# Own, edge and sink tiles of a unit mixed into two key tiles

## The edit

In a unit with p of 4 or more the own tile, the edge tile and the sinks stand in two key tiles instead of three. The "far" tile holds keys 64 to 127 of the edge tile and keys 0 to 63 of the own tile. The other tile depends on the query: for queries 0 to 63 of each head it is "low" (sinks and keys 0 to 63 of the edge tile), for queries 64 to 127 "high" (keys 64 to 127 of the own tile and sinks), each a product of 4 x 64 = 256 columns. ScalarE stores the keys (kf, now 2560 columns a head) so that each mixed tile is one run of columns, with some keys stored twice. VectorE copies the values into three mixed tiles for each p. The masks follow. The space comes from moving buffers, so that three output weight tiles (wob 5 to 7) and the first feed-forward weights (wbf) load after other buffers come free.

```diff
+def key_at(pos):
+    if pos % 2 == 0:
+        return 1536 + 64 * pos
+    p = (pos - 1) // 2
+    return 384 * (7 - p) if p >= 4 else 384 * (3 - p) + 192
...
-                [(own - 3, 4), (own - 2, 5)], [(own - 1, 8), (0, 9)]]
+                [(own - 3, 4), (own - 2, 5)], [(own - 1, 8)]]
...
+             R0 + 4096 * c if c < 5 else R5 + 4096 * (c - 5) if c < 8 else R2 + 4096 * (c - 8)) for c in range(16)]
+    v_far = A("v_far", [128, 2048], BF16, R0 + 20480)
+    v_low = A("v_low", [128, 2048], BF16, R0 + 24576)
+    v_high = A("v_high", [128, 2048], BF16, R0 + 28672)
...
+        for c in range(5):
             g.dma_start(out=wob[c].ap(), in_=wo[c, :, :]).then_inc(d_wo, 16)
         for h in range(12, 16):
             load_wq(h)
+        for c in range(5, 8):
+            g.wait_ge(*wq_used(7 + c))
+            g.dma_start(out=wob[c].ap(), in_=wo[c, :, :]).then_inc(d_wo, 16)
         for w in range(192):
-            if w < 4:
-                g.wait_ge(*wq_used(12 + w))
+            if w == 0:
+                g.wait_ge(*wq_used(15))
+            elif w < 5:
+                g.wait_ge(p_y, 32)
             elif w < NRING:
-                g.wait_ge(p_y, 32)
+                g.wait_ge(p_c, 56)
             else:
                 g.wait_ge(*w_used(w - NRING))
...
+            if ORD[s] >= 4 and g == 0:
+                at = kv * 2560 + key_at(2 * ORD[s] + 1)
+                t.matmul(SB[k % 2][:, 0:512], kf.ap()[:, at + 256:at + 384],
+                         qyh.ap()[:, s * 2048 + kv * 512:s * 2048 + (kv + 1) * 512],
+                         start=True, stop=True, skip_group_check=True)
+                t.matmul(_ap(ps_t, 1024 * (k % 2) + 512, [[4096, 128], [128, 4], [1, 64]]), kf.ap()[:, at + 128:at + 256],
+                         _ap(qyh, s * 2048 + kv * 512, [[16384, 128], [128, 4], [1, 64]]),
+                         start=True, stop=True, skip_group_check=True)
+                t.matmul(_ap(ps_t, 1024 * (k % 2) + 576, [[4096, 128], [128, 4], [1, 64]]),
+                         kf.ap()[:, at + 64:at + 192],
+                         _ap(qyh, s * 2048 + kv * 512 + 64, [[16384, 128], [128, 4], [1, 64]]),
+                         start=True, stop=True, skip_group_check=True).then_inc(p_s, 1)
+                return
             for j, (pos, _) in enumerate(groups_of(ORD[s])[g]):
-                at = kv * 2048 + tile_of(pos) * 128
+                at = kv * 2560 + key_at(pos)
...
+                t.wait_ge(v_mix, 8 - ORD[s])
+                at = (7 - ORD[s]) * 512 + kv * 128
+                t.matmul(YB[u % 2], v_far.ap()[:, at:at + 128], pt[u % 2].ap()[:, 3072:3584],
+                         start=True, stop=False, skip_group_check=True)
+                t.matmul(_ap(ps_t, 512 * (4 + u % 2), [[4096, 128], [128, 4], [1, 64]]),
+                         v_low.ap()[:, at:at + 128], _ap(pt[u % 2], 3584, [[4608, 128], [128, 4], [1, 64]]),
+                         start=False, stop=False, skip_group_check=True)
+                t.matmul(_ap(ps_t, 512 * (4 + u % 2) + 64, [[4096, 128], [128, 4], [1, 64]]),
+                         v_high.ap()[:, at:at + 128], _ap(pt[u % 2], 3648, [[4608, 128], [128, 4], [1, 64]]),
+                         start=False, stop=False, skip_group_check=True)
+                return
+            tiles = groups_of(ORD[s])[g]
+            for j, (pos, b) in enumerate(tiles):
                 at = tile_of(pos) * 512 + kv * 128
                 mm = t.matmul(YB[u % 2], vt.ap()[:, at:at + 128], pt[u % 2].ap()[:, b * 512:(b + 1) * 512],
-                              start=(g == 0 and j == 0), stop=(g == n - 1 and j == 1), skip_group_check=True)
+                              start=(g == 0 and j == 0), stop=(g == n - 1 and j == len(tiles) - 1),
+                              skip_group_check=True)
...
+        def mixtures(i):
+            own, edge = [512 * tile_of(pos) for pos, _ in groups_of(7 - i)[0]]
+            sink = 512 * tile_of(0)
+            to = slice(512 * i, 512 * (i + 1))
+            v.tensor_copy(v_far.ap()[0:64, to], vt.ap()[64:128, edge:edge + 512])
+            v.tensor_copy(v_far.ap()[64:128, to], vt.ap()[0:64, own:own + 512])
+            v.tensor_copy(v_low.ap()[0:64, to], vt.ap()[0:64, sink:sink + 512])
+            v.tensor_copy(v_low.ap()[64:128, to], vt.ap()[0:64, edge:edge + 512])
+            v.tensor_copy(v_high.ap()[0:64, to], vt.ap()[64:128, own:own + 512])
+            v.tensor_copy(v_high.ap()[64:128, to], vt.ap()[0:64, sink:sink + 512]).then_inc(v_mix, 1)
+        v.wait_ge(p_k1, I1["k", 3, 3] + 1)
+        v.wait_ge(a_k1, I1["v", 15, 0] + 1)
+        for i in range(4):
+            mixtures(i)
...
+                add(u, 2, 512, acc[:, 0:512], acc[:, 512:1024])
             elif p >= 4:
-                add(u, 2, 1024, acc[:, 0:1024], w[:, 4096:5120])
-                add(u, 3, 512, acc[:, 0:512], acc[:, 512:1024])
+                add(u, 3, 512, acc[:, 0:512], w[:, 4096:4608])
...
-                a.copy(kf.ap()[:, x * 2048 + y * 512:x * 2048 + (y + 1) * 512], bk).then_inc(a_k1, 1)
+                at = x * 2560
+                if y < 2:
+                    own = _ap(kf, at + 768 * y, [[10240, 128], [384, 2], [1, 128]])
+                    again = _ap(kf, at + 768 * y + 320, [[10240, 128], [384, 2], [1, 64]])
+                    a.copy(own, _ap(ps_t, 512 * (i % 8) + 128, [[4096, 128], [256, 2], [1, 128]]))
+                    a.copy(again, _ap(ps_t, 512 * (i % 8) + 128, [[4096, 128], [256, 2], [1, 64]]))
+                    for j in (0, 2):
+                        to = at + key_at(2 * ORD[4 * y + j] + 1)
+                        ac = a.copy(kf.ap()[:, to:to + 128], bk[:, 128 * j:128 * (j + 1)])
+                else:
+                    if y == 2:
+                        a.copy(_ap(kf, at + 128, [[10240, 128], [384, 4], [1, 64]]),
+                               _ap(ps_t, 512 * (i % 8), [[4096, 128], [0, 4], [1, 64]]))
+                    ac = a.copy(kf.ap()[:, at + 512 * y + 512:at + 512 * y + 1024], bk)
+                ac.then_inc(a_k1, 1)
...
-                a.activation(pt[u % 2].ap()[:, 4096:4608], SB[k % 2][:, 0:512], AF.Exp, scale=SCALE)
-                a.activation(pt[u % 2].ap()[0:SINK, 4608:5120], SB[k % 2][0:SINK, 512:1024], AF.Exp,
-                             scale=SCALE).then_inc(a_e, 1)
+                a.activation(pt[u % 2].ap()[:, 4096:4608], SB[k % 2][:, 0:512], AF.Exp, scale=SCALE).then_inc(a_e, 1)
...
-    first = edge if par == 1 else edge & (k >= SINK)
-    return np.ascontiguousarray(np.concatenate([diag, edge, valid, first], axis=1).astype(BF))
+    far = np.where(k < 64, k + 64 > q, k - 64 <= q)
+    low = (k < SINK) | ((k >= 64) & (k - 64 > q))
+    low_first = low if par == 1 else (k < SINK) | ((k - 64 >= SINK) & (k - 64 > q))
+    high = ((k < 64) & (k + 64 <= q)) | ((k >= 64) & (k - 64 < SINK))
+    near = np.where(q < 64, low, high)
+    near_first = np.where(q < 64, low_first, high)
+    return np.ascontiguousarray(np.concatenate([diag, valid, far, near, near_first], axis=1).astype(BF))
```

More of the change, by code:

```diff
@@ L140, in build_nc @@
     wd = nc.dram_tensor("wd_pe", [64, 128, 2048], F32, kind="ExternalInput").ap()
-    mk = nc.dram_tensor("masks", [128, 512], BF16, kind="ExternalInput").ap()
+    mk = nc.dram_tensor("masks", [128, 640], BF16, kind="ExternalInput").ap()
     id16 = nc.dram_tensor("ident16", [128, 128], BF16, kind="ExternalInput").ap()
@@ L147, in build_nc @@
     BASE = nc.lookup_mloc(_probe).addr + 32
-    nc.alloc_sbuf_tensor("manual_region", [128, 208672], mybir.dt.uint8)
+    nc.alloc_sbuf_tensor("manual_region", [128, 211200], mybir.dt.uint8)
     def A(name, shape, dtype, offset):
         return nc.alloc_sbuf_tensor_at(name, shape, dtype, offset=BASE + offset)
-    R0, R1, R2, R3, R4, R5, R6, R7 = 0, 32768, 65536, 98304, 131072, 163840, 180224, 207872
+    R0, R1, R2, R3, R4, R5, R6, R7 = 0, 32768, 65536, 98304, 131072, 167936, 184320, 208896
     h1oth = A("h1oth", [128, 16384], BF16, R0)
@@ L157, in build_nc @@
     xt = ([A(f"xt{i}", [128, 2048], F32, R2 + 8192 * i) for i in range(3)]
-          + [A(f"xt{3 + i}", [128, 2048], F32, R6 + 10240 * i) for i in range(2)])
+          + [A(f"xt{3 + i}", [128, 2048], F32, R6 + 9216 * i) for i in range(2)])
     h1t = [A(f"h1t{i}", [128, 2048], BF16, R2 + 24576 + 4096 * i) for i in range(2)]
@@ L161, in build_nc @@
     wkb = A("wkb", [128, 8192], BF16, R3 + 16384)
-    kf = A("kf", [128, 8192], BF16, R4)
-    vt = A("vt", [128, 8192], BF16, R4 + 16384)
+    kf = A("kf", [128, 10240], BF16, R4)
+    vt = A("vt", [128, 8192], BF16, R4 + 20480)
     wqr = [A(f"wqr{i}", [128, 2048], BF16, R5 + 4096 * i) for i in range(4)]
     qyh = A("qyh", [128, 16384], BF16, R3)
[L167 to L170, removed]
+    wob = [A(f"wob{c}", [128, 2048], BF16,
+             R0 + 4096 * c if c < 5 else R5 + 4096 * (c - 5) if c < 8 else R2 + 4096 * (c - 8)) for c in range(16)]
+    v_far = A("v_far", [128, 2048], BF16, R0 + 20480)
```

(39 more changed lines are left out.)

## The computation

```python
causal = j <= i
band = j >= i - (WINDOW - 1)          # WINDOW = 1024
mask = (causal & band) | (j < SINK)   # SINK = 4
att = softmax(where(mask, q @ k.T * scale, -inf))
x = x + layernorm((att @ v) @ Wo.T)
x = x + layernorm((silu(gate) * up) @ Wd.T)   # gate, up from layernorm(x)
```

## Baseline

| | before |
|---|---|
| median of 3 runs | 1843.26 us (1843.16 to 1843.27) |
| profiled execution: time | 1843.33 us |
| its span, slowest core (others from 1838.8) | 1841.8 us |
| TensorE busy | 1798.3 us (98%) |
| VectorE busy | 470.6 us (26%) |
| ScalarE busy | 387.0 us (21%) |
| chain that ended last | TensorE 95%, VectorE 2%, DMA 2% |
| score products, line 392 | 240 of 512 columns |
| value products, line 408 | 240 of 512 columns |

### Profiler output for the unedited kernel

How to read it: one execution, slowest core, us unless ns; L and a number is a source line. 1 busy time by engine, 2 the same in 40 slices (tenths; PEclk the granted TensorE clock), 3 DMA queues, 4 the chain that set the end, 5 groups by cost and what they waited for, 6 DMA issues and landing times.

```text
span 1841.8 us, 22222 instructions; the slowest of 8 cores (1838.8 to 1841.8 us)
## 1 busy us (share of the span) xinstructions
PE 1798.3 (98%) x8576; PEld 824.4 (45%) x8576; DVE 470.6 (26%) x686; ACT 387.0 (21%) x574; POOL 124.8 (7%) x240
## 2 busy tenths in 40 slices
PE   3999999999999999999999999999999999999997
PEld 2544444444444444444444444444444444444443
DVE  4620455466621100211101112101101211101257
ACT  2432777756420000000000000000000000000014
POOL 0000110000000000000000000000000000000000
PEclk9999999999999999999999999999999999999999
DMA  9731783324664555454554555455555454554547
GB/s 239 218 50 27 123 126 47 60 65 128 160 114 70 79 82 74 75 80 69 79 82 69 79 82 74 74 75 75 79 82 75 74 80 69 79 81 69 81 83 249
DMA packets 42006, 169.38 MB, mean 92 GB/s; under 512 B 4784, under 2 KB 4912, under 8 KB 37424
## 3 DMA queue, kind: packets, MB, share of 16 engines
q0 software_dynamic: 33408, 121.65, 44.2%
q1 hardware_dynamic: 8496, 46.30, 8.1%
HBM read 274.89 MB, written 14.68 MB: 157 GB/s over the span
## 4 chain that ended last, share of the span: by engine, by line
PE 95%; DVE 2%; DMA 2%; issue 1%; ACT 1%; POOL 0%; DVEq 0%; ACTq 0%; POOLq 0%; SPq 0%
PE ps L476 48%; PE ps L505 23%; PE ps L441 5%; PE ps L430 5%; PE ps L366 3%; PE ps L357 3%; PE ps L392 3%; PE ps L408 3%; PE ps L372 1%; DMA wvb<-wv_pe 1%; PE ps L349 1%; DVE bn L556 1%; DMA xt<-x_tiles 1%; PE ps L418 0%; DMA wbf<-wd_pe 0%
## 5 line engine op out<-in xcount | busy, mean ns | idle before, releaser
L476 PE MATMUL ps<-qyh,wbf 128*128 128x512 bf16 x4096 | 885.0, 379 | 0.0
L476 PEld LDWEIGHTS ps<-qyh,wbf 128*128 128x128 bf16 x4096 | 400.7, 98 | 482.8
L505 PE MATMUL ps<-wbf,a_sb 128*128 128x512 bf16 x2048 | 442.8, 379 | 1.0 <-DMA wbf<-wd_pe 1.0
L836 ACT ACTIVATE silu<-ps 128x512 f32<-128x512 f32 x128 | 76.3, 597 | 1118.5 <-PE ps L476 1118.5
L505 PEld LDWEIGHTS ps<-wbf,a_sb 128*128 128x128 bf16 x2048 | 200.3, 98 | 242.9 <-issue 1.5
L680 DVE TENSOR_TENSOR a_sb<-silu,ps 128x512 bf16<-128x512 f32 x128 | 87.9, 687 | 784.8 <-PE ps L476 784.3
L335 POOL DMA_DIRECT2D wbf<-wgu_pe x128 | 67.5, 528 | 962.6 <-PE ps L476 632.7
L695 DVE TENSOR_TENSOR out_tm<-out_tm,ps 128x512 f32<-128x512 f32 x96 | 65.6, 684 | 217.7 <-PE ps L505 217.5
L441 PE MATMUL ps<-wob,qyh 128*128 128x512 bf16 x512 | 119.1, 379 | 1.0 <-DVE qyh L624 1.0
L430 PE MATMUL ps<-h1own,wqr 128*128 128x512 bf16 x384 | 113.9, 379 | 2.3 <-ACT zi L803 1.9
L774 ACT ACTIVATE pt<-ps 128x1024 bf16<-128x1024 f32 x104 | 106.5, 1024 | 24.8 <-PE ps L392 16.5
(11 more groups left out here) (64 smaller groups left out, 723.5 us busy)
## 6 DMA issues: line engine op xcount, KB each, us to landing
wbf<-wgu_pe POOLq DMA_DIRECT2D x128, 512.0 KB, 6.4
wbf<-wd_pe POOLq DMA_DIRECT2D x64, 512.0 KB, 6.3
xt<-x_tiles SPq DMA_DIRECT2D x15, 1024.0 KB, 10.1
wqr<-wq_pe POOLq DMA_DIRECT2D x16, 512.0 KB, 6.5
wob<-wo_t POOLq DMA_DIRECT2D x16, 512.0 KB, 20.3
xo<-x_tiles SPq DMA_DIRECT2D x8, 1024.0 KB, 7.8
x_out<-out_tm SPq DMA_DIRECT2D x14, 512.0 KB, 5.6
x2s<-row SPq DMA_DIRECT2D x6, 1024.0 KB, 9.8
```

The costliest lines, as they stand in the source:

```text
L476: mm = t.matmul(FP[n % 4][part], wbf[w % NRING].ap()[:, c * 128:(c + 1) * 128], _ap(qyh, ts * 8192 + c * 128, [[16384, 128], [2048, 4], [1 ...
L505: mm = t.matmul(bk, a_sb.ap()[:, ic * 1024 + tt * 128:ic * 1024 + (tt + 1) * 128], wbf[w % NRING].ap()[:, i * 512:(i + 1) * 512], start=(i ...
L836: a.activation(silu_t[n % 2].ap(), FP[n % 4][0], AF.Silu).then_inc(a_silu, 1)
```

## A guess before measuring

TensorE was taken to set the pace where the change acts, with ScalarE close behind. 1843.3 - 6.9 (products removed) + 0.4 (late weights, small waits) = 1836.8 us, range 1834.8 to 1839.6 us.

## Measured

About level: a run takes 0.37% less time than it did.

The changed kernel took 1836.67 us (median), the kernel before 1843.21 us over the same runs: 6.54 us less, ratio 0.9963 with a 95% interval of 0.9952 to 0.9975. The slowest core's span fell from 1841.8 to 1835.0 us. One of the changed kernel's six runs took 1996.2 us, with the four cores of one die at a mean granted clock of 0.91 to 0.92; the ratio goes by the other five.

What follows compares the result with a forecast made beforehand.

Steps and rivals of the forecast that it cites:

- TensorE does 32 products of 512 columns less: In the 16 units with p of 4 or more, one score and one value product go: 32 x 0.215 = 6.9 us.
- ScalarE was close behind but not the limit: Where the change acts, ScalarE is busy 33.10 of 40 us, behind TensorE; it loses a 0.57 us exponential a unit.
- Two strided halves at the price of one whole: Edge and sink parts become products of 256 columns, each at half of a 512-column product, with no extra cost.
- The added copies hid: ScalarE's repeated key writes and VectorE's 24 half-height copies should hide behind the first query products, 27.6 us.
- The 0.4 us of small losses: Charge for a wait of 0 to 1 us on the late-loaded output weights and for small waits.
- Slower by halves at full price and a late weight: Halves cost full products, cancelling 6.9 us, and the late output weight stalls TensorE 6.5 us: 1849.8 us; chance of slower 0.04.

## Review

### Why the prediction was right

**The main cause: TensorE does 32 products of 512 columns less in a stretch where it is the limit.** The prediction priced this at 32 x 0.215 = 6.9 us of the 1843.3 us, took 0.4 us off that for small losses, and forecast 1836.8 us; 1836.67 us was measured. In the kernel before, leaving out those 32 products alone gave 1837.50 us and took 6.1 us off the stretch from the first scores to the first feed-forward product; in the changed kernel, putting 32 products back alone gave 1843.97 us. So the gain is bound to the products, from either side. That the whole time agrees to 0.1 us is in part luck, since the feed-forward part alone differs by up to 1.2 us from core to core; the stretch itself, 6.5 us shorter on all cores, is the firmer agreement.

**ScalarE was close behind but not the limit, as the prediction said.** Dropping the 16 sink exponentials alone freed 7.4 us of ScalarE and left the kernel at 1843.66 us, with the stretch at 315.2 us as before.

**Two strided halves at the price of one whole: right, on thin evidence.** The tile that depends on the query is two products of 256 columns, one for each half of the queries, and the prediction took each at half of 512 columns. Starts of the 256-column products are 0.11 us apart, 0.21 us for 512 columns, though each half has a weight load of its own; joining all 32 pairs into whole products shortened the stretch by 0.1 us. The prediction had read this from identity products of 128 columns at 72 ns. That row does not show it: a quarter of 215 ns would be 54 ns, and those operands are not strided. The Trainium skill, "TensorE: Matmul & The Clock Gate", section "Back-to-back issue gap", gives columns / 2.4 + 2.5 ns at the full clock as the gap of an isolated product; an estimate by that page is 109 ns for 256 columns and 216 ns for 512, and this trace agrees with both. For a stream of weight loads and products the same section of the Trainium skill gives about 131 ns at 512 columns; the stream of this trace runs at 0.21 to 0.22 us a product, so here the measurement decides. The Trainium skill, "SBUF — State Buffer", section "Door 1: The DMA port swizzle (why [64,N] ≈ [32,N])", note on cachelines, says that any non-contiguous PSUM access pattern significantly slows products down; these halves write PSUM in four runs of 64 with gaps between them, and no such slowing shows at 0.11 us a half, so for runs of this length the measurement decides.

**The added copies hid: right.** The prediction let the copies of values and the second stores of keys hide behind the first query products. VectorE's 24 copies took about 0.29 us each and ran between 161.1 and 168.4 us, 20 us before the first score product at 188.4 us. ScalarE's key stores grew by 6.6 us (from 16 at 0.586 us to 8 x 0.372 + 8 x 0.272 + 16 x 0.292 + 4 x 0.372 + 8 x 0.588 us), and the first query product still starts at a median over the cores of 159.15 us before and 159.2 us after, with 27.6 us from it to the first score product in both kernels.

**The 0.4 us of small losses: right as a sum, half wrong as a list.** The prediction charged it for a wait of 0 to 1 us on the late output weights and for small waits. No wait on those weights is in the trace, and that the sum still came out is luck in part. Their issues (count, duration ns, first and last start us) and the spread of landing times of all 16 output weights, from the view of that tile after:

```profile
L349 POOL DMA_DIRECT2D wob<-wo_t x3: 527/527/530, 336.2 to 350.0; - x3
...
DMA to landing us min/median/max: 5.5/15.8/28.5
```

The last is issued at 350.0 us, and the output projection starts at 358.0 us, right behind the scores before it. The waits of TensorE (us in total, times, longest) show where something was lost instead, before:

```profile
PE ps L430 <- ACT zi L803: 1.9, 3, 0.8
...
PE ps L441 <- DVE qyh L624: 1.0, 1, 1.0
PE ps L418 <- ACT row L794: 0.6, 1, 0.6
```

and after:

```profile
PE ps L484 <- ACT zi L886: 1.9, 3, 0.8
PE ps L495 <- DVE qyh L695: 1.0, 1, 1.0
PE ps L472 <- ACT row L877: 0.8, 1, 0.8
```

and in the kernel before without the 32 products (core 1):

```profile
PE ps L422 <- ACT row L798: 1.0, 1, 1.0
...
PE ps L422 <- DVE tq L592: 0.2, 1, 0.2
```

In the stretch from the first scores to the first feed-forward product all small waits stay as they were but the last: the product that sums a unit's weights waits 0.8 us instead of 0.6 us for ScalarE to copy a bank of the output projection. With less to do, TensorE gains more time up to there than ScalarE does. (A wait of 1.0 us for a feed-forward weight, on the core shown before, lies behind the stretch and comes and goes with the core: none to 1.0 us before, none to 0.7 us after.)

The starts of all products in the stretch (core 3 before, core 7 after) account for the whole 0.4 us. The step from one 512-column product to the next is 215.8 ns in both, so 32 products are worth 6.91 us. The wait just named takes back 0.22 us. The 64 halves are 109.1 ns apart, 1.2 ns more than half of 215.8 ns, which takes 0.08 us. Three more products start late, by 0.03, 0.03 and 0.08 us, too little for the list of waits: 0.14 us. That leaves 6.91 - 0.22 - 0.08 - 0.14 = 6.47 us, and on these two cores the stretch went from 315.18 to 308.71 us.

The same count shows why leaving out the products alone gave only 6.0 to 6.1 us. There the weight-sum product of one unit starts 0.34 us late for VectorE's sum of the weights, the wait for ScalarE's copy of the bank is 0.47 us longer than before, and two starts are 0.03 us later: 6.91 - 0.34 - 0.47 - 0.06 = 6.04 us. The unit in question (start us, duration us), without the products alone:

```profile
303.98 0.69 DVE L592 TENSOR_TENSOR tq<-tq,pt 128x1024 bf16<-128x1024 bf16 x1
...
304.77 0.42 DVE L592 TENSOR_TENSOR tq<-tq 128x512 bf16<-128x512 bf16 x1
304.79 0.38 PE L412 MATMUL ps<-pt,vt 128*128 128x512 bf16 x1
...
305.35 0.38 PE L422 MATMUL ps<-tq,ones 128*128 128x512 bf16 x1 [0.18 <-DVE tq L592]
```

and in the changed kernel:

```profile
306.36 0.42 DVE L659 TENSOR_TENSOR tq<-tq,pt 128x512 bf16<-128x512 bf16 x1
...
306.69 0.38 PE L461 MATMUL ps<-pt,vt 128*128 128x512 bf16 x1
...
306.93 0.38 PE L472 MATMUL ps<-tq,ones 128*128 128x512 bf16 x1
```

With the sink tile in the sum, VectorE has two steps left there, 0.69 and 0.42 us, and ends 0.40 us after the last value product starts; the change leaves one step of 0.42 us, which ends 0.09 us after it, and the next product is 0.03 us late. By these rows, about 0.3 us of the difference is VectorE's shorter sum. Why the bank wait is 0.25 us shorter in the changed kernel is not settled.

**Slower by halves at full price and a late weight (1849.8 us in the prediction): neither happened,** as the starts 0.11 us apart and the missing wait show.

### What to carry to other kernels

When the trace shows an engine packed start to start through a stretch, count its work there in columns, and a saving in columns can be priced to a few tenths of a microsecond; then look for the places where the neighbours, now with less time, turn part of it into waits. Nearly empty tiles (here one with four useful rows) can share the rows that masked tiles leave unused, and if the right partner depends on the query, the product can be split by query at the price of one. Compare the length of one stage over all cores when the whole time scatters more than the effect.

### What the runs showed of the hardware

Strided operands cost next to nothing here: the 256-column products read their moving operand and write PSUM in four runs of 64 columns, and start 109.1 ns apart, where half of the 215.8 ns of a plain 512-column product is 107.9 ns. Transposes of 128 columns in the same stretch start 56 ns apart, each with its own weight load. VectorE's copies of 64 x 512 bf16 took 0.284 to 0.291 us whether they moved rows to the other half of the partitions or stayed in the same half.
